# A twelve-block decoder on one core: two groups of four batches as two interleaved streams, with no loop

## The edit

Every buffer and semaphore now exists twice, once for each group (`stream(k, ...)`), and stream k has four of the eight PSUM banks. Each stage is written as a function of a step number. One list of (stream, stage, step) is made by the host, and each engine's program is written out along that same list. While stream 0 is in stage n, stream 1 is in stage n-1, their steps merged evenly; the last three blocks run with stream 1 three steps behind.

Inside a stream: scores have one pair of banks instead of two, probabilities are turned and copied in halves, exponentials have two buffers, and the four batches are normed together at the end of a stage. In four of the five multi-head attentions (l0x, l1x, l2a, l3x) the softmax sums come from additional small matmuls with a constant (`pick`), and ScalarE makes the reciprocals as exp(-ln), in place of a reduction on VectorE. `fill` is gone. In l0f and in the small MLP of l1x the activation table is switched to Gelu and back at each step. The loops, the drains and the clearing of semaphores are gone.

```diff
-            with pe.Fori(0, GROUPS) as i:
-                l0a_pe(pe)
-                for s in pe_stages:
-                    s(pe)
-                l3a_first_pe(pe)
-                turn_around(pe, i, 0)
-            turn_quantised(pe)
-            with pe.Fori(0, GROUPS) as i:
-                second_pe(pe)
-                turn_around(pe, i, GROUPS)
+            for k, stage, n in order + order_last:
+                halves[k]["pe"][stage](pe, n)
...
+        def merged(*parts):
+
+            steps = [((n + 0.5) / count, k, stage, n) for k, stage, count in parts for n in range(count)]
+            return [s[1:] for s in sorted(steps, key=lambda s: (s[0], s[1]))]
...
+        for n in range(len(STAGES) + 1):
+            parts = [(k, STAGES[n - k], steps[STAGES[n - k]]) for k in range(STREAMS) if 0 <= n - k < len(STAGES)]
+            order += merged(*parts)
...
+            def bank(b, n=512):
+                return PS[:, 4 * k + b, 0:n]
...
+                    if sums:
+                        for col in range(4):
+                            h = 4 * s + col
+                            t = nc.tensor.matmul(bank(3)[32 * col:32 * col + 32, 128:256],
+                                                 c("pick", 32 * (2 * half + s), 32)[0:K],
+                                                 PT[0:K, m % 2, h * 128:(h + 1) * 128], start=False, stop=last,
+                                                 skip_group_check=True)
...
+            def attend_pe(pe, h, a, K, low=None, full=None, scored=False):
+                u = h // 2
+                if 1 <= u <= UNITS and h < HALVES - 1:
+                    if h % 2 == 0:
+                        pe.wait_ge(*at("exps", a * UNITS + u))
+                    turn_half(pe, a * UNITS + u - 1, h % 2, K, unit_E(u - 1, K))
+                if h % 2 == 0 and u < UNITS and not scored:
+                    scores(pe, a, u, K, low, full)
+                if values_of(h) is not None:
+                    values(pe, a, values_of(h), K)
...
+                if 1 <= i < 2 * EXPERTS and (i == 1 or i % 2 == 0):
+                    e = i // 2
+                    act.preload_act_table_set("gelu_and_others")
+                    for t in range(TILES):
...
+                        nc.scalar.activation(hidden(n % 8), bank(n % 2), ACT.Gelu,
+                                             bias=w("l0f_b1", n, 1)).then_inc(sem("l0f_gelu"), 1)
+                    act.preload_act_table_set("natural_log_exp_and_others")
```

More of the change, by code:

```diff
@@ L111, in constants, with signal_places, take @@
     return c
+STREAMS = GROUPS
+STAGE_SIGNALS = [
[33 rows of a table added]
+]
+LAST_SIGNALS = [
[3 rows of a table added]
+]
+STAGES = ["l0a", "l0x", "l0f", "l1a", "l1x", "l1f", "l2a", "l2x", "l2f", "l3q"]
+def signal_places():
+    slots, places = {}, {}
+    def take(engine, stage, counts):
+        free = [s for s in slots.setdefault(engine, []) if s["stage"] <= stage - 2]
+        for name, total in counts.items():
+            if free:
+                s = free.pop(0)
+            else:
+                s = {"sem": name, "count": 0}
+                slots[engine].append(s)
+            s["stage"] = stage
+            yield name, total, s
+    for stage, engine, counts in STAGE_SIGNALS:
+        for name, total, s in take(engine, STAGES.index(stage), counts):
+            places[name] = [(s["sem"], s["count"] + k * total) for k in range(STREAMS)]
+            s["count"] += STREAMS * total
+    for k in range(STREAMS):
+        for engine, counts in LAST_SIGNALS:
+            for name, total, s in take(engine, 100, counts):
+                places.setdefault(name, [None] * STREAMS)[k] = (s["sem"], s["count"])
+                s["count"] += total
+    return places
 def decoder(nc, x_in, ctx_in, mask_in, w128_in, w64_in, w16_in, w8_in, row_in, con_in, out):
@@ L262, in fill @@
[L262 to L277, removed]
@@ L280, in norms_dve @@
[L280 to L295, removed]
@@ L297, in norms_pe @@
[L297 to L337, removed]
-                    one, bias = low(g)
-                    m = nc.tensor.matmul(bank_, one[rows], bias[rows], start=False, stop=True)
-            for bank_ in banks:
-                if full is not None:
-                    m = nc.tensor.matmul(bank_, *full, start=False, stop=True)
-            m.then_inc(sem("scores"), 1)
@@ L1828, in quantise @@
-        def quantise(link, src, blocks, dst):
+        SCALE = DH ** -0.5
+        def quantise(link, src, blocks, dst, at):
             n = 32 * blocks
-            y, y2, a, b = flatE[:, 0:n], flatE[:, 512:512 + n], flatE[:, 1024:1024 + n], flatE[:, 1536:1536 + n]
-            inv, rnd = flatE[:, 2048:2048 + n], flatE[:, 2560:2560 + n]
-            top, scale, rs = (small[:, 1024 + 16 * k:1024 + 16 * k + blocks] for k in range(3))
+            y, y2, a, b, inv, rnd = (at(n * j, n) for j in range(6))
+            top, scale, rs = (at(6 * n + blocks * j, blocks) for j in range(3))
@@ new lines, in ranks @@
+        def ranks(link, logits, M, n, tie, rank, t1, t2):
+            other, own = bc(logits, 2, n), bc(logits, 3, n)
+            link(nc.vector.tensor_tensor(t1, other, own, ALU.is_gt))
+            link(nc.vector.tensor_tensor(t2, other, own, ALU.is_equal))
+            link(nc.vector.tensor_tensor(t2, t2, bc(tie.rearrange("p (e f) -> p e f", e=n), 1, M), ALU.mult))
+            link(nc.vector.tensor_tensor(t1, t1, t2, ALU.add))
+            link(nc.vector.tensor_reduce(rank, t1, AX.X, ALU.add))
@@ new lines, in stream, with l3q_pe, l3q_act @@
+            qkv = [SP[:, GT * j:GT * j + GT] for j in range(3)]
+            L3Q_STEPS = 1
+            def l3q_pe(pe, i):
+                pe.wait_ge(*at("xT_ready", 10))
+                pe.wait_ge(once("l3_weights"), 6)
+                for j in range(3):
+                    nc.tensor.matmul(bank(j), l3_wT[:, 128 * j:128 * j + 128], XT[:, :],
+                                     start=True, stop=True).then_inc(sem("l3_qkv"), 1)
+            def l3q_act(act, i):
+                for j in range(3):
+                    act.wait_ge(*at("l3_qkv", j + 1))
+                    nc.scalar.activation(qkv[j], bank(j), ACT.Copy).then_inc(sem("l3_qkv_kept"), 1)
@@ new lines, in l3q_dve @@
+            def l3q_dve(dve, i):
+                for j in range(3):
+                    dve.wait_ge(*at("l3_qkv_kept", j + 1))
+                    nc.vector.bn_stats(ch_stats[:, j, 6 * k:6 * k + 6], qkv[j]).then_inc(once("channel_stats"), 1)
+            causal_att, causal_on = g4(E[:, 0:512]), g4(E[:, 512:1024])
+            p_sum = small[:, 0:GROUP]
+            p_turned, vmat = PT[:, 0, 0:512], PT[:, 1, 0:512]
+            flat_ONT = ONT[:].rearrange("p g d -> p (g d)")
+            L3A_STEPS = 8
@@ new lines, in four, with l3a_pe @@
+            def four(pe, b, first, second, turn=False):
+                for g in range(GROUP):
+                    t = slice(g * 128, (g + 1) * 128)
+                    if turn:
+                        m = nc.tensor.transpose(bank(b)[:, t], first[:, t], ident)
+                    else:
+                        m = nc.tensor.matmul(bank(b)[:, t], first[:, t], second(t), start=True, stop=True)
+                return m
+            def l3a_pe(pe, i):
+                if i == 0:
+                    pe.wait_ge(*at("l3a_normed", 3))
+                    four(pe, 3, qkv[2], None, turn=True).then_inc(sem("l3a_v"), 1)
+                if i == 1:
+                    for g in range(GROUP):
+                        t = slice(g * 128, (g + 1) * 128)
+                        nc.tensor.matmul(bank(0)[:, t], qkv[0][:, t], qkv[1][:, t], start=True, stop=False)
+                        m = nc.tensor.matmul(bank(0)[:, t], ident_bf[:, :], causal_bf[:, 0], start=False, stop=True)
+                    m.then_inc(sem("l3a_scores"), 1)
+                if i == 3:
+                    pe.wait_ge(*at("l3a_exp", 1))
+                    four(pe, 1, E[:, 0:512], None, turn=True).then_inc(sem("l3a_pT"), 1)
+                if i == 4:
+                    pe.wait_ge(*at("l3a_v_kept", 1))
+                    pe.wait_ge(*at("l3a_pT_kept", 1))
+                    four(pe, 2, p_turned, lambda t: vmat[:, t]).then_inc(sem("l3a_o"), 1)
+                if i == 5:
+                    pe.wait_ge(*at("l3a_on", 1))
+                    four(pe, 3, E[:, 512:1024], None, turn=True).then_inc(sem("l3a_oT"), 1)
+                if i == 6:
+                    pe.wait_ge(*at("l3a_oT_kept", 1))
+                    four(pe, 0, flat_ONT, lambda t: l3_proj[:, :]).then_inc(sem("y_done"), 1)
+                if i == 7:
+                    turn_x(pe, 10, 1, X)
@@ new lines, in l3f_pool @@
+            def l3f_pool(pool, i):
+                if i == 0:
+                    add_bias(pool, 11, r("l3f_b"))
+            return {
+                "X": X,
+                "stored": lambda sp: sp.wait_ge(*at("x_ready", 13)),
```

(72 more changed lines are left out.)

3073 lines of the change are left out of this document (1555 added, 1518 removed), and 36 rows, old and new, of tables (LAST_SIGNALS, STAGE_SIGNALS).

## The computation

```python
x = _layernorm(x + _L0_attn_ref(x, ...))
x = _layernorm(x + _L0_xattn_ref(x, ctx_1024, mask_BxS2_bk0, ...))
x = _layernorm(x + _L0_ffn_ref(x, ...))
x = _layernorm(x + _L1_attn_ref(x, ...))
x = _layernorm(x + _L1_xattn_ref(x, ctx_1024, ctx_1024, ...))
x = _layernorm(x + _L1_ffn_ref(x, ...))
x = _layernorm(x + _L2_attn_ref(x, ...))
x = _layernorm(x + _L2_xattn_ref(ctx_1024, x, ...))
x = _layernorm(x + _L2_ffn_ref(x, ...))
x = _layernorm(x + _L3_attn_ref(x, ...))   # mean and var of xa over axis=(0, 1): all batches
x = _layernorm(x + _L3_xattn_ref(x, ctx_1024, ctx_1024, ...))
x = _layernorm(x + _L3_ffn_ref(x, ...))
```

## Where the time went without the edit

| What | Before |
|---|---|
| Median of 3 runs | 1207.76 us (1204.62 to 1210.51) |
| The profiled execution | 1205.8 us, span 1204.0 us |
| TensorE matmuls busy | 813.1 us, 68% |
| VectorE busy | 741.7 us, 62% |
| ScalarE busy | 506.2 us, 42% |
| GpSimd busy | 198.6 us, 16% |
| Mean granted TensorE clock | 0.74 |
| Chain of waits that ended last | PE 42%, DVE 37%, ACT 10%, issue 8% |

### One profiled run, no edit

One profiled execution on the slowest core, in us unless ns is written; L12 is line 12 of the kernel. 1 busy time (PEld: TensorE's weight loads), 2 busy tenths in 40 slices (PEclk: granted clock), 3 DMA queues, 4 the chain that ended last, 5 costly groups with the idle time before them and its releaser, 6 DMA issues.

```text
span 1204.0 us, 13919 instructions
## 1 busy us (share of the span) xinstructions
PE 813.1 (68%) x4815; PEld 539.7 (45%) x4829; DVE 741.7 (62%) x1585; ACT 506.2 (42%) x1236; POOL 198.6 (16%) x186
## 2 busy tenths in 40 slices
PE   2879976379774675658889753797756756574472
PEld 1745754145342444527557541453424455243352
DVE  2573144854778869735731448647778698456476
ACT  2453432454245745324444324542457453233342
POOL 2100010000103427321000110001024273010010
PEclk9997985588886566569889865888755665575595
DMA  9000000000000000000000000000000000000000
GB/s 365 35 1 1 1 1 1 1 1 1 1 1 0 1 1 1 1 2 2 1 1 1 1 1 1 1 0 1 1 0 1 1 1 1 0 1 1 0 0 17
DMA packets 1782, 13.41 MB, mean 11 GB/s; under 512 B 216, under 2 KB 368, under 8 KB 1200
## 3 DMA queue, kind: packets, MB, share of 16 engines
q1 hardware_dynamic: 1712, 12.52, 2.7%
HBM read 12.00 MB, written 0.52 MB: 10 GB/s over the span
## 4 chain that ended last, share of the span: by engine, by line
PE 42%; DVE 37%; ACT 10%; issue 8%; POOL 1%; DMA 1%; SPq 0%; DVEq 0%; POOLq 0%; ACTq 0%
PE PS L833 5%; PE PS L842 5%; DVE mx L350 5%; PE PS L363 3%; DVE E L351 3%; DVE VB L1675 3%; ACT PT L372 3%; PE PS L391 2%; PE PS L273 2%; PE PS L334 2%; PE PS L1207 1%; DVE X L259 1%; DVE stats L247 1%; PE PS L1214 1%; DVE sums L401 1%
## 5 line engine op out<-in xcount | busy, mean ns | idle before, releaser
L363 PE MATMUL PS<-con,E 128*77 128x128 f32 (+1 forms) x672 | 114.0, 325 | 38.1 <-POOL E L1484 35.8
L363 PEld LDWEIGHTS PS<-con,E 128*77 128x77 f32 (+1 forms) x672 | 95.1, 177 | 55.6 <-POOL E L1484 41.8
L372 ACT ACTIVATE PT<-PS 77x1024 f32<-77x1024 f32 (+1 forms) x88 | 88.9, 1013 | 46.7 <-PE PS L363 46.2
L789 DVE SCALAR_TENSOR_TENSOR Y<-PS,small,Y 128x128 f32<-128x128 f32 x128 | 36.0, 344 | 102.4 <-PE PS L842 81.9
L334 PE MATMUL PS<-VB,QT 32*128 32x308 f32 (+1 forms) x320 | 76.4, 597 | 29.2 <-DVE big L351 16.0
L317 POOL TENSOR_TENSOR VB<-KT,con 128x308 f32<-128x308 f32 (+1 forms) x40 | 30.1, 768 | 399.0 <-DVE KT L1315 200.3
L391 PE MATMUL PS<-PT,VS 77*32 77x128 f32 (+1 forms) x1280 | 62.9, 324 | 48.4 <-ACT PT L372 48.1
L350 DVE TENSOR_REDUCE mx<-PS 128x8 f32<-128x616 f32 (+1 forms) x80 | 70.2, 878 | 26.0 <-PE PS L334 12.2
L564 ACT ACTIVATE E<-E 128x616 f32<-128x616 f32 (+1 forms) x48 | 39.9, 830 | 80.9 <-DVE E L351 80.9
L391 PEld LDWEIGHTS PS<-PT,VS 77*32 77x32 f32 (+1 forms) x1280 | 36.7, 125 | 80.4 <-ACT PT L372 45.3
L273 PE MATMUL PS<-con,X 128*128 128x128 f32 x72 | 30.3, 421 | 58.6 <-DVE X L259 54.0
(11 more groups left out here) (376 smaller groups left out, 1826.6 us busy)
## 6 DMA issues: line engine op xcount, KB each, us to landing
w<-w_in SPq DMA_DIRECT2D x2, 2048.0 KB, 15.1
w<-w_in SPq DMA_DIRECT2D x1, 2325.5 KB, 22.4
w<-w_in SPq DMA_DIRECT2D x1, 2003.5 KB, 26.6
con<-con_in SPq DMA_DIRECT2D x1, 952.5 KB, 5.3
row<-row_in SPq DMA_DIRECT2D x1, 777.0 KB, 7.3
x_all<-x_in SPq DMA_DIRECT2D x1, 512.0 KB, 3.3
out<-x_all SPq DMA_DIRECT2D x1, 512.0 KB, 2.6
w<-w_in SPq DMA_DIRECT2D x1, 406.0 KB, 5.9
```

Source lines behind the costliest of these rows:

```text
L363: t = nc.tensor.transpose(PS[0:K, turned_bank(m, two) + h // 4, (h % 4) * 128:(h % 4) * 128 + 128], src[:, h * K:(h + 1) * K], ident)
L372: nc.scalar.activation(PT[0:K, m % 2, :].rearrange("p (b k) -> p b k", b=2), PS[0:K, b:b + 2, :], ACT.Copy).then_inc(sem("probs_kept"), 1)
```

## On the chip

The edit saved 10.0% of the run time.

The kernel after takes 1086.88 us (median of 4, 1086.39 to 1090.59) against 1209.13 us before (median of 4 in the same comparison). The ratio is 0.900, with a 95% interval of 0.897 to 0.903.

What follows compares the result with a forecast made beforehand. The prediction held that dependences inside one group, not one engine, bound the kernel; slots at their fuller engine with some waiting sum to 1050 us, plus 15 us for common order and half the banks: 1065 us, range 970 to 1180.

Steps and rivals of the forecast that it cites:

- a group alone leaves waits that the other group's stage can fill: Whole kernel: dependences inside one group leave engines waiting, and the other group's stage fills those waits; 1065 us forecast.
- long chains within each stream: Each stream: one score pair and two exponential buffers lengthen its chain, and rigid order makes chains add up; about 1240 us.
- the way to a slower kernel: Whole kernel: long chains adding up, with Gelu switches holding TensorE, give about 1240 us; chance of slower by over 0.5% 0.09.
- 15 us on all that a common order and half the banks cost: All engines: one stands still for one stream while the other is ready, more so with half the banks; 15 us added.
- VectorE was to end near 650 us: VectorE: loses 57.0 us of softmax sums and some small norm instructions from 741 us, ending near 650 us.
- 50 us of sums: TensorE: up to 1024 more small matmuls at 49 ns each, about 50 us.
- ScalarE was to gain 60 us: ScalarE: half-split copies of probabilities and the table switches add some 60 us.
- has room: ScalarE: said to have room for the some 60 us added by split copies and table switches.
- Gelu switches that hold TensorE: Expert slots: Gelu table switches hold TensorE, part of the case that ends at about 1240 us.
- The sum of the pairs: All slots: each pair taken as its two stages' fuller engine with some waiting; 1050 us, with 15 us added 1065.
- The two pairs with the first experts: Slots l0f+l0x and l1a+l0f: estimated at 115 and 110 us.
- the mixture attention's pair: Slot l2f+l2x: estimated at 145 us.

## Looking back

### Why the prediction was right in direction and range, and where it missed

**What the change wins comes from interleaving: right, and shown.** The prediction held that a group alone leaves waits that the other group's stage can fill. With the same instructions, but each stage of one stream written behind that of the other ("apart" below), the kernel took 1429.4 us; interleaved step by step it took 1086.9. These 342 us are the main cause of the measured gain. Merged in blocks of four steps it took 1273.0 us (1262 to 1285), more than the 1208 us of the kernel before. So it is not enough that two stages are under way at the same time. Each engine's program is one list, and it fills a wait only with what stands next in it: with the same instructions, the order alone decides between 1087, 1273 and 1429 us.

**What the gain consists of.** With TensorE's clock held up by unused matmuls, but nothing interleaved, the kernel took 1383.6 us and not 1429.4. So at least 46 of the 342 us are the clock. Apart, the granted clock in three of the attentions is 0.52 to 0.54, so TensorE runs there at 1.2 GHz nearly all the time. Interleaved with experts, the first cross attention has 0.94 and the one with the learned temperature 0.80, so most of the time is at 2.4 GHz. The same 5715 matmuls are busy for 940.6 us in one case and 786.0 in the other. The Trainium skill, TensorE: Matmul & The Clock Gate, Part 1, puts it that "the default state is throttled, and activity releases the throttle"; by that rule a filled wait also makes the matmuls beside it faster, and the trace agrees. (Busy time alone does not tell the clock: the last section has a stretch that is nearly full at 0.50.) The rest, up to 297 us, is what is left for the filled waits; it was not divided further.

**What it costs to make the streams: missed, and a larger term than the gain itself.** The prediction named long chains within each stream (one pair of score banks, two buffers) as the way to a slower kernel, but put 15 us on all that a common order and half the banks cost. Apart from interleaving, the streams' structure made the kernel 221 us slower (1429 against 1208 us), nearly all of it in the attentions: 71 us for the first cross attention where it had been 37, 98 for the one with the second softmax where it had been 67. A unit of the causal attention took 7.7 us on average where it had taken 4.1. Interleaving first had to win that back, which is why 342 us end as 121. The traces name two causes. One is the clock. The change also dropped the unused matmuls, and the first cross attention's granted clock fell from 0.91 to 0.52. In the middle of it TensorE is busy for 11.23 of 11.60 us at 0.50, with the matmuls of the sums among its work, and a unit takes 5.8 us where it had taken 2.9. Holding the clock up (0.781 on average, above the 0.74 of the kernel before) took 46 us off. The other is a stream's own chain. The attention with the second softmax had a clock of 0.54 before and 0.52 with the steps apart, and lost 31 us all the same; with the clock at 0.86, and the added matmuls in the way, it got no shorter (100 us). There half a turning, the scores, VectorE's steps and the mixing on GpSimd follow each other in a closed chain of 10.2 us for each unit, where a unit had taken 6.4, and TensorE idles for 5.7 us of it. The order of scores and turning is worth 20 us: with the steps apart and each unit's scores issued ahead of the turning of the last unit's probabilities, it took 1409.6 us. In the attention with the learned temperature the scores of all units come first, every 2.5 us before and apart alike, and the stage still went from 65 to 87 us, so the single pair of score banks is not its cause. What the single bank for turned probabilities, the halved copies and the two buffers cost was not tested one by one, and stays open. Interleaved, the same reordering was worth nothing (1089.4 us) in the three attentions that it reaches.

**The work that moved: its size was about right on VectorE, and the sums' part of it won nothing.** VectorE was to end near 650 us and ended at 630.7. But interleaved, the sums on VectorE hold nothing up: with a reduction of their size back on VectorE and their matmuls left out on TensorE, the kernel took 1078.1 us, 9 us less. On TensorE the prediction added 50 us of sums and took off 20 of fills, to 843 us; it measured 786.0. The sums have a row of 56.9 us, but they overlap their neighbours, and the kernel without them has only 41.4 us less of TensorE time. The fills had been 25.4 us, and 11.4 us of turning the old sums went too. The mean clock rose from 0.74 to 0.777, but it did not make every matmul shorter: a value product went from 324 to 311 ns, a score product from 597 to 629. The remainder was not broken down. ScalarE was to gain 60 us and gained 4. The loads in the first experts were there (41 us, where 5 had been), and the halved copies cost 4 us more than the whole ones. Against that, the norms' two activations, taken for four batches at once, fell from 43.5 to 13.0 us, and the copies of the transposed output from 22.3 to 11.9.

**ScalarE "has room" for the table switches: wrong.** The prediction named Gelu switches that hold TensorE as a part of its way to a slower kernel, and gave them no time in its sum. Without the 32 loads of the first experts the kernel took 1070.0 us, 17 less, nearly all of it in the two pairs that hold those experts; TensorE's waits ahead of the experts' first products fell from 13.6 to 2.7 us. The Trainium skill, ScalarE: Activation LUTs, What ACT_TABLE_LOAD costs, gives 1283 ns for a load and a drain on top, about 2.66 us for each switch. The trace has 1283 ns for each load here, and no drain beside it: a load at 180.66 us is followed by the next activation at 181.95, and leaving out the 32 loads took 41.2 us off ScalarE's busy time. For this kernel the measured 1283 ns stand.

**The sum of the pairs: 1065 us against 1088.8 us of the profiled execution, close by luck, with errors that cancel.** I took every pair as its fuller engine with some waiting (l0x + l0a stands for stream 0 in the first cross attention and stream 1 in the first attention, and so on). Where an attention meets another stage without experts filling TensorE, that is too little, since no engine is full there: l0x + l0a 65 against 79.8, l1x + l1a 80 against 102.9 (TensorE busy for 70.7, at a clock of 0.63), l1f + l1x 80 against 91.0, l2x + l2a 95 against 111.5, the last three blocks 120 against 136.3. These five miss by 81.5 us. The two pairs with the first experts, the mixture attention's pair and the mixture attention alone (110 against 84.2, which is just its time before) were put 48.9 us too long. With 6.2 us missing in the start and in l2a + l1f, and 15 us of allowance, that leaves 24. The range and the direction held; most of the parts were off by 5 to 26 us each. One reading was no evidence either: that TensorE's 813 us and VectorE's 741 add up to more than the span of 1204 shows that the two overlapped, not that they waited. What shows the waits is that the fuller of the two was busy for only 68% of the span.

### What to carry to other kernels

Before two chains are interleaved, price what the split of buffers and banks makes each of them cost alone: here it took 221 of the 342 us that interleaving won. Interleave finely enough that the next instruction in the list can fill the wait: here blocks of four steps lost the whole gain. And look for one-off costs such as table loads at the place where they stand in the common order, not in the engine's average.

### What the runs showed of the hardware

Matmuls whose result is not used made the kernel with the steps apart 46 us faster, though they took 195 us of TensorE themselves: the granted clock went from 0.654 to 0.781, and the useful matmuls' busy time from 940.6 to 796 us. I had not expected a stretch in which TensorE is busy for 53 of 71 us, the first cross attention with the steps apart, to have a granted clock of only 0.52. In the middle of it TensorE has hardly any idle time, and the clock stays at 0.50:

```profile
84.50:96.10 11.60, 11.23 (x100) 7.11 (x96) 3.49 (x5) 4.15 (x9) 0.00 (x0) 0.50 0.00 1
```

So a TensorE that is almost always busy is not always at 2.4 GHz. With the added matmuls ahead of each step of half a unit the same stage took 61.5 us at 0.86:

```profile
58.20:119.66 61.46, 47.30 (x448) 27.78 (x455) 19.07 (x45) 18.64 (x37) 10.93 (x9) 0.86 0.01 1
```

A higher clock did not shorten every stage. The attention with the second softmax, a stream alone, took 98 us at a granted clock of 0.52 and 100 us at 0.86, with the added matmuls in it.
